# The last two slots of a gated cross-attention kernel written out, with their gate products split

**Trace summary.** How to read it: one execution, slowest core, us unless ns; L and a number is a source line. 1 busy time by engine, 2 the same in 40 slices (tenths; PEclk the granted TensorE clock), 3 DMA queues, 4 the chain that set the end, 5 groups by cost and what they waited for, 6 DMA issues and landing times.

```text
span 494.4 us, 12113 instructions
## 1 busy us (share of the span) xinstructions
PE 454.2 (92%) x3273; PEld 392.1 (79%) x3273; DVE 465.7 (94%) x3394; ACT 312.8 (63%) x664; POOL 325.3 (66%) x440
## 2 busy tenths in 40 slices
PE   7878859999999999999999999999999999889891
PEld 4546648888888888889889888888888989789891
DVE  4799999999999999999999999999999999975595
ACT  3585547686766567575758666656757575635653
POOL 5978455867677868585876767786858484728200
PEclk9965879999999999999999999999999999979997
DMA  8920000000000000000000000000000000000234
GB/s 281 307 70 1 1 2 2 0 3 2 2 1 3 2 2 0 2 3 2 1 2 3 2 2 1 1 3 1 3 1 3 1 2 2 1 1 2 87 110 145
DMA packets 12883, 13.06 MB, mean 26 GB/s; under 512 B 1168, under 2 KB 12688, under 8 KB 12816
## 3 DMA queue, kind: packets, MB, share of 16 engines
q1 hardware_dynamic: 12384, 12.25, 7.7%
q10 hardware_dynamic: 432, 0.05, 0.1%
HBM read 8.10 MB, written 4.19 MB: 25 GB/s over the span
## 4 chain that ended last, share of the span: by engine, by line
DVE 84%; PE 9%; issue 2%; POOL 2%; ACT 1%; DMA 1%; SPq 0%; POOLq 0%; ACTq 0%; DVEq 0%
DVE top L631 27%; DVE neg L637 21%; DVE kept L637 20%; DVE negmin L672 8%; PE s_ps L1207 2%; PE g_ps L1207 2%; DVE st L661 2%; DVE st L555 2%; DVE rden L687 1%; DMA hpre<-w_attn_dram 1%; PE c_ps L1317 1%; PE pt_ps L1169 1%; PE pt_ps L1207 1%; DVE xres L725 1%; DVE hpre L718 1%
## 5 line engine op out<-in xcount | busy, mean ns | idle before, releaser
L631 DVE MAX8 top<-neg 128x8 f32<-128x77 f32 x1024 | 150.1, 225 | 0.1
L637 DVE MATCH_REPLACE8 neg<-top,neg 128x77 f32<-128x77 f32 x512 | 108.0, 226 | 0.0
L637 DVE MATCH_REPLACE8 kept<-top,neg 128x77 f32<-128x77 f32 x512 | 107.0, 224 | 0.1
L427 POOL TENSOR_TENSOR neg<-neg,negmin 128x1232 f32<-128x1232 f32 x31 | 69.8, 2250 | 49.3 <-DVE negmin L672 49.3
L1317 PE MATMUL c_ps<-vbd,probT 128*128 128x51 f32 (+2 forms) x640 | 77.1, 278 | 0.0
L1317 PEld LDWEIGHTS c_ps<-vbd,probT 128*128 128x128 f32 (+1 forms) x640 | 76.0, 196 | 0.4
L878 ACT ACTIVATE probT<-pt_ps,escale 128x512 f32<-128x512 f32 x64 | 44.3, 696 | 35.7 <-PE pt_ps L1169 35.7
L1169 PE MATMUL pt_ps<-ident,kept 128*128 128x128 f32 x320 | 48.9, 285 | 10.3 <-ACT kept L943 7.8
L1262 PE MATMUL s_ps<-kbd,qT 64*128 64x154 f32 (+2 forms) x320 | 55.6, 400 | 0.0
L1010 ACT ACTIVATE ctxnT<-o_ps 128x256 f32<-128x256 f32 x32 | 12.3, 383 | 62.7 <-PE o_ps L1338 62.7
L1262 PEld LDWEIGHTS s_ps<-kbd,qT 64*128 64x128 f32 (+1 forms) x320 | 33.9, 193 | 19.8 <-issue 14.8
(11 more groups left out here) (225 smaller groups left out, 1155.8 us busy)
## 6 DMA issues: line engine op xcount, KB each, us to landing
xres<-x_dram SPq DMA_DIRECT2D x16, 256.0 KB, 4.7
out_dram<-xres SPq DMA_DIRECT2D x16, 256.0 KB, 2.2
hpre<-w_ffn_dram SPq DMA_DIRECT2D x1, 2048.0 KB, 12.1
hpre<-w_attn_dram SPq DMA_DIRECT2D x2, 256.0 KB, 4.6
brow<-brows_dram SPq DMA_DIRECT2D x1, 384.0 KB, 5.6
hpre<-ctxT_dram SPq DMA_DIRECT2D x1, 308.0 KB, 3.4
wa<-w_attn_dram SPq DMA_DIRECT2D x1, 256.0 KB, 4.9
wa<-w_attn_dram SPq DMA_DIRECT2D x8, 32.0 KB, 5.5
```

What stands on the lines that cost most here:

```text
L427: nc.gpsimd.tensor_tensor(neg[:, v], neg[:, v], negmin[:, v].rearrange("p (h o) -> p h o", o=1) .broadcast_to([P, H, NK]), ALU.add).then_i ...
L631: done = nc.vector.max(top[:, h], neg[:, u, h])
L637: done = nc.vector.match_replace(dst[:, u, h], top[:, h], neg[:, u, h], -BIG)
```

**Starting point.**

| what | value |
|---|---|
| median of 3 runs | 495.62 us (495.53 to 500.07) |
| the profiled execution's own time | 496.13 us |
| its span in the profile | 494.4 us |
| busy, share of the span | PE 92%, DVE 94%, ACT 63%, POOL 66% |
| chain that ended last, of the whole span | DVE 84%, PE 9% |
| granted TensorE clock, 430 to 440 us | 0.72 of full |
| granted TensorE clock, 440 to 445 us | 0.89 of full |
| granted TensorE clock, 445 to 485 us | 1.00 of full |
| PE busy, 450 to 485 us | 32.4 of 35 us |
| DVE busy, 450 to 485 us | 23.3 of 35 us |

**Task.**

```python
x = x + tanh(g_xattn) * attention(layernorm(x), ctx)   # scores, top 64 of 77, softmax, @ wo
y = layernorm(x)
def step(c, xt):                                       # c: 1024 x 256, 4 steps
    ft = sigmoid(xt @ wf.T + c @ uf.T + bf)
    it = sigmoid(xt @ wi.T + c @ ui.T + bi)
    gt = tanh(xt @ wc.T + c @ uc.T + bc)
    return ft * c + it * gt
c_final = scan(step, in_c, y)
h = tanh(y @ wo.T + c_final @ uo.T + bo)
x = x + tanh(g_ffn) * h
```

**Change tried.** Only the last three half-slots and the end differ; everything before slot (15, 0) is as it was.

- In slot (15, 0) TensorE also does the second gate of pair 13, one half ahead of the output projection of tile 29, one half behind it. It stood in slot (15, 1).
- Slot (15, 1) and what follows are written out for each engine. The gates of pair 14 are done as `old_products` (state's part) and `new_products` (input's part), and the state's part comes before the input's transposed rows are there. Pair 14's inputs lie in `last_yTh` and `last_yTl`, pair 15's in `yTh` and `yTl` (the other way round before).
- Pair 15's gates go to the banks `c_ps`, `o_ps` and `s_ps[0]` (before: `g_ps`, `pt_ps[1]`, `s_ps[0]`); `out_state(1)` goes to `pt_ps[1]` (before: `o_ps`).
- `bias_rows` and the elementwise work of GpSimd stand elsewhere in their order, and so do the steps of ACT and DVE.
- The last block of the output: bias, input's part and state's part of pair 15 are all summed in `pt_ps[0]`, and ACT takes its tanh from there. Before, input's part was copied to `hpre` by ACT, and DVE added state's part. `out_state(3)` is done twice, once for pairs 3, 7 and 11, once for pair 15.

```diff
         def gate_bank(k, g):
...
             if isinstance(k, int) and k == IT - 1:
-                return (g_ps[:], pt_ps[1][:], s_ps[:, 0])[g]
+                return (c_ps[:], o_ps[:], s_ps[:, 0])[g]
...
         def state_bank(j):
-            return (g_ps[:], o_ps[:], s_ps[:, 2], s_ps[:, 1])[j]
+            return (g_ps[:], pt_ps[1][:], s_ps[:, 2], s_ps[:, 1])[j]
...
@@ block.gpsimd
-            pipeline(pool, slot, FIRST, IT, BEGIN, END)
+            pipeline(pool, slot, FIRST, IT - 1, BEGIN, END)
+            slot(IT - 1, 0)
+            residual(T - 3)
+            deviation(T - 3)
             bias_rows()
-            slot(IT, 0)
-            inverse_deviation(T - 1, mv2, ve2, rs2, nm2, ln2_var, ln2_eps, rs2_in, rstd2, yhat_in)
+            pool.wait_ge(yT_in, IT - 1)
+            nc.gpsimd.tensor_tensor(last_yTl[:], yT[:], last_yTh[:].bitcast(F32), ALU.subtract).then_inc(yTl_in, 1)
+            divide(T - 2, 0)
+            input_gate(IT - 3)
+            input_part_of(IT - 3)
+            new_state(IT - 3)
+            state_low(IT - 1)
+            residual(T - 2)
+            deviation(T - 2)
+            divide(T - 1, 1)
+            deviation(T - 1)
...
@@ block.vector
-            add_state(3, 3)
             finish(3, 2)
             finish(3, 3)
...
@@ block.scalar
+            magnitudes(T - 1, 1)
+            attention(T - 2)
+            gate(IT - 3, 3)
+            exps(IT, 0, (0, 1))
+            last_high(1)
+            exps(IT, 0, (2,))
+            act.wait_ge(state_in, IB + IT - 2)
+            gate(IT - 2, 0)
+            second_norm(T - 2, 0)
+            context(T - 1)
+            tanhs(0, (0, 1))
+            turned_context(T - 1, 1)
             tanhs(0, (2, 3))
...
             gate(IT - 2, 1)
+            gate(IT - 2, 2)
+            second_norm(T - 1, 1)
...
-            act.wait_ge(out_in_ps, 2)
-            nc.scalar.activation(hpre[:, IT - 1].rearrange("p u d -> p (u d)"), pt_ps[0][:], ACT.Copy
-                                 ).then_inc(last_h_copied, 1)
             tanhs(3, range(B))
...
@@ block.tensor
+                if u == 0 and slot_is(i, IT - 1):
+                    pe.wait_ge(gate_done, 4 * k + 1)
+                    gate(k, 1, (0,))
...
+                    project(t - 1, 1 - u)
+                if u == 0 and slot_is(i, IT - 1):
+                    gate(k, 1, (1,))
...
-            pipeline(pe, slot, FIRST + 1, IT, BEGIN, END)
-            slot(IT, 0)
...
+            pipeline(pe, slot, FIRST + 1, IT - 1, BEGIN, END)
+            slot(IT - 1, 0)
+            before, last_k = IT - 2, IT - 1
+            pe.wait_ge(mag_in, T - 1)
+            transposes(T - 2, 1, (0,))
+            pe.wait_ge(raw_in, T - 1)
+            pe.wait_ge(state_l_in, IT - 1)
+            old_products(before, 0)
+            transposes(T - 2, 1, (1, 2))
+            old_products(before, 1)
+            pe.wait_ge(probT_in, 3 * (T - 2) + 2)
+            turn_yhat(before)
+            context(IT - 1, 1)
+            pe.wait_ge(gate_done, 4 * (IT - 3) + 2)
+            gate(IT - 3, 2, (0, 1))
+            turn_context(T - 2, 0)
+            old_products(before, 2)
+            project(T - 2, 0)
+            pe.wait_ge(ctxs_in, T - 1)
+            out_input(c_ps, yTh, yTl).then_inc(gate_ps, 1)
+
+            pe.wait_ge(mag_in, T)
+            pe.wait_ge(yT_in, IT - 1)
+            transposes(T - 1, 0, (0, 1))
+            out_state(0).then_inc(u_ps, 1)
+            transposes(T - 1, 0, (2,))
+            pe.wait_ge(yTl_in, IT - 1)
+            new_products(before, 0, last_yTh, last_yTl).then_inc(gate_ps, 1)
+            context(IT, 0)
+            out_state(1).then_inc(u_ps, 1)
+            turn_context(T - 1, 1)
+            new_products(before, 1, last_yTh, last_yTl, (0,))
+            project(T - 1, 1)
+            new_products(before, 1, last_yTh, last_yTl, (1,)).then_inc(gate_ps, 1)
+            new_products(before, 2, last_yTh, last_yTl).then_inc(gate_ps, 1)
+
+            pe.wait_ge(state_l_in, IT)
+            pe.wait_ge(ctxs_in, T)
+            old_products(last_k, 0)
             turn_yhat(last_k)
-            gate(last_k - 1, 2, (0, 1))
-            out_state(1)
...
+            pe.wait_ge(last_x2_in, 1)
+            pe.wait_ge(ctxT_in, T)
+            old_products(last_k, 1)
+            pe.wait_ge(gate_done, 4 * before + 1)
+            old_products(last_k, 2).then_inc(last_parts, 1)
             pe.wait_ge(last_yTh_in, 1)
             pe.wait_ge(last_yTl_in, 1)
...
+            new_products(last_k, 0, yTh, yTl).then_inc(last_gate_ps, 1)
+            new_products(last_k, 1, yTh, yTl).then_inc(last_gate_ps, 1)
+            out_state(2).then_inc(u_ps, 1)
+            new_products(last_k, 2, yTh, yTl).then_inc(last_gate_ps, 1)
+            bias_row(pt_ps[0][:])
+            out_input(pt_ps[0], yTh, yTl, start=False, skip_group_check=True).then_inc(out_in_ps, 1)
             pe.wait_ge(sum_in, 3 * B - 1)
...
+            out_input(state_bank(2), last_yTh, last_yTl, start=False, skip_group_check=True).then_inc(out_in_ps, 1)
+            out_state(3).then_inc(u_ps, 1)
+            out_state(3, pt_ps[0]).then_inc(last_u_ps, 1)
```

More of the change, by code:

```diff
@@ L462, in slot @@
                     set_up_state()
-                if u == 0 and there(i - 2, IT) and not slot_is(i, IT):
+                if u == 0 and there(i - 2, IT):
                     old_part_of(i - 2)
@@ L680, in slot @@
                     largest(top2, u, range(CUT + 2, H)).then_inc(top2_in, 1)
-                if u == 0 and slot_is(i, IT):
-                    for b in range(B):
-                        add_state(0, b)
                 if there(t - 1):
@@ L757, in _ @@
             pipeline(dve, slot, FIRST, IT, BEGIN, END)
-            slot(IT, 0)
+            state_low(0)
+            dve.wait_ge(x2_in, T - 1)
+            dve.wait_ge(rstd2, T - 2)
+            nc.vector.bn_stats(st2[:], xres[:, T - 2]).then_inc(ln2_stat, 1)
+            dve.wait_ge(ln2_stat, T - 1)
+            nc.vector.bn_aggr(mv2[:], st2[:]).then_inc(ln2_var, 1)
+            add_state(0, 0)
+            add_state(0, 1)
+            state_low(1)
+            add_state(0, 2)
+            add_state(0, 3)
+            twice_old_part(0)
+            dve.wait_ge(ctxs_in, T)
+            dve.wait_ge(ctxn_in, T - 1)
+            nc.vector.reciprocal(rden[:], ctxs[:].rearrange("p (h d) -> p h d", d=DH + 1)[:, :, DH]
+                                 ).then_inc(rden_in, 1)
             finish(0, 0)
@@ L773, in _ @@
             dve.wait_ge(rstd2, T)
[L774 to L777, removed]
+            for b in range(B):
+                add_state(1, b)
             dve.wait_ge(last_yTh_in, 1)
-            nc.vector.tensor_tensor(last_yTl[:].rearrange("p k u n -> p (k u n)"), pt_ps[0][:],
-                                    last_yTh[:].rearrange("p k u n -> p (k u n)").bitcast(F32), ALU.subtract
+            nc.vector.tensor_tensor(yTl[:].rearrange("p k u n -> p (k u n)"), pt_ps[0][:],
+                                    yTh[:].rearrange("p k u n -> p (k u n)").bitcast(F32), ALU.subtract
                                     ).then_inc(last_yTl_in, 1)
             twice_state(0)
+            finish(0, 2)
             state_low(2)
[L784 to L787, removed]
+            finish(0, 3)
+            finish(1, 0)
+            finish(1, 1)
+            twice_old_part(1)
+            finish(1, 2)
             for b in range(B - 1):
                 add_state(2, b)
-            twice_old_part(1)
+            finish(1, 3)
+            twice_state(1)
             finish(2, 0)
+            state_low(3)
             finish(2, 1)
-            twice_state(1)
-            state_low(3)
             finish(2, 2)
@@ L923, in tanhs @@
                     if k == IT - 2:
-                        act.wait_ge(out_in_ps, 1)
+                        act.wait_ge(out_in_ps, 2)
                         h = state_bank(j)
+                    elif k == IT - 1:
+                        act.wait_ge(last_u_ps, 1)
+                        h = pt_ps[0][:]
                     else:
@@ L1000, in slot @@
                     state_high(i - 1)
-                if u == 0 and there(k, IT) and not slot_is(i, IT):
+                if u == 0 and there(k, IT):
                     at_least(act, state_in, IB + k)
                     gate(k, 0)
-                if u == 0 and slot_is(i, IT):
-                    tanhs(0, (0, 1))
                 if there(t - 1):
@@ L1013, in slot @@
                     gate(k, 2)
-                if u == 0 and slot_is(i, IT):
-                    at_least(act, state_in, IB + k)
-                    gate(k, 0)
                 if u == 0 and there(i + 1, IT):
@@ L1071, in _, with attention @@
             turned(2)
-            pipeline(act, slot, FIRST, IT, BEGIN, END)
-            slot(IT, 0)
-            tanhs(0, (2, 3))
[L1077 to L1081, removed]
+            def attention(s):
+                at_least(act, x2_in, s)
+                at_least(act, attn_ps, s + 1)
```

(116 more changed lines are left out.)

36 lines of the change are left out of this document (9 added, 27 removed).

**Estimate beforehand.** VectorE's last top 64 was taken to bound the kernel to about 448 us, TensorE from 450 to 485 us. Gains of 2.9 + 2.4 + 0.8 + 0.6 = 6.7 us gave 488.8 us, range 485.8 to 493.5 us.

**Effect.** Change in run time: -1.1%.

The changed kernel took 492.3 us (median of 5 runs, 489.74 to 493.94), the kernel before 497.26 us (5 runs, 495.53 to 500.07). The ratio is 0.9894 with a 95% interval of 0.9858 to 0.993: 1.1% faster, by 5.3 us of 497.26, and between 3.5 and 7.1 us by the interval. The profiled execution of the changed kernel took 493.94 us, with a span of 492.2 us.

The account below looks back on a forecast made before the run.

Parts of the forecast that it names:

- Pauses around the projection, and the low clock behind them: Around tile 29's projection: filling TensorE's pauses keeps full clock for the 24 matmuls behind, 2.9 instead of 5.25 us, worth 2.4 us.
- Moving a gate of 2.9 us out of the later work: Pair 13's second gate, put into the pauses around tile 29's projection, takes 2.9 us out of TensorE's later work.
- the state's part of pair 14: Pair 14's gates: these parts need nothing late, so TensorE can run on through to 448 us; no gain of its own given.
- VectorE's last top 64: Up to about 448 us this sets the pace; from 450 to 485 us TensorE does.
- The pause ahead of the last projection: TensorE's wait of 0.76 us there is covered by half a gate, counted as 0.8 us.
- The addition taken out of the closing chain: At the end, one addition of 0.61 us leaves VectorE's last chain, counted as 0.6 us.
- The second copy of the state's products: Last state products done a second time, 1.4 us, beside VectorE at no cost.
- My likeliest case: Whole kernel faster by over 1%, chance 0.74.
- The rival that did not come: Tile 31's projection to transposed rows, about 5 us, opens as a pause, clock falls (2.4 us): about 496 us; no separate chance.

**Why the prediction was right, and where its sum was off.**

**The main cause of the outcome.** In the kernel before, TensorE bounds the last 50 us, and the change gives it something to do while it would wait. Two parts do this, and neither does it alone. Counted from tile 29's context division to the end, the kernel before took 63.8 us and the changed one 57.5 us. With only the second gate of pair 13 moved into the pauses around the projection of tile 29 it took 61.1 us. With the whole change but that move it took 62.7 us. With the whole change but the split of pair 14's gates (state's part early, input's part late) it took 64.8 us. The whole is worth 6.3 us; of these, 2.6 us are fewer pauses (4.9 us down to 2.3), 2.6 us are clock, and 0.3 us come from the last block of the output. For the remaining 0.8 us no run gives a cause. The experiment without the split keeps the order that was made for it; in the old order, with the gate moved and the bias rows prepared earlier, 60.5 us are reached without a split, so split and order together bring at most 3.0 us more. Which part of that is the split's and which the new order's of GpSimd, ScalarE and VectorE, no run separates.

**Pauses around the projection, and the low clock behind them: right.** I had said that products put there would keep TensorE at full clock, worth 2.4 us. Dummy products in the same pauses of the kernel before, which take no work away, shortened the closing stretch by 2.6 us; the granted clock over 430 to 440 us went from 0.72 to 1.00 (2.4 GHz), and the 24 products behind from 5.25 to 2.9 us. The Trainium skill, "TensorE: Matmul & The Clock Gate", section "What's actually happening", says "the default state is throttled, and activity releases the throttle". The runs agree: products of zeros, whose result nobody reads, held the clock at 1.00.

**Moving a gate of 2.9 us out of the later work: right in the changed kernel, wrong as a term of its own.** I added 2.9 us for the move and 2.4 us for the clock, as if either stood by itself. Moved alone it gave 2.7 us in all, as much as the dummy products, because TensorE then stood waiting further on: 0.40 us for exponentials, 0.49 us for a context division and 1.12 us for the bias rows. What turned the 2.9 us into time was the state's part of pair 14, in the order written for it: 36 products that need nothing late. I had named it in half a sentence and given it no price. It has one: without it the changed kernel, otherwise left as it is, is 7.3 us longer, since pauses of 0.73 and 2.09 us open, the clock falls to 0.50 and stays low for about ten us. I had also said that VectorE's last top 64 sets the pace up to about 448 us. The chain that ended last does not bear that out: in the kernel before it leaves VectorE's top 64 at 430.1 us and runs mostly over TensorE from there, with ScalarE and GpSimd between, while the last top 64 goes on beside it until 448.2 us. So it was TensorE's own pauses and low clock that held the work up, and filling them is what gave room.

**The pause ahead of the last projection: that one closed, another opened.** I had counted 0.8 us for it. The pause of 0.76 us is indeed gone, but the one ahead of the context transposes of the last tile grew from 0.19 to 0.78 us. TensorE has no less to do between the context products and those transposes (13 products instead of 12). It is the division by GpSimd that comes later: it starts 0.71 us after VectorE begins the reciprocal instead of 0.40 us, and takes 1.05 us instead of 0.62.

**The addition taken out of the closing chain: half of its size.** I had counted 0.6 us. With the last block put back as before, the closing stretch is 0.3 us longer, for in the changed kernel VectorE waits for ScalarE's tanh in the time that it gained. The second copy of the state's products costs nothing to be seen, as forecast.

**The sum.** Forecast 6.7 us, found 6.3 us in the two traces. The order is right, one term too many (the closed pause) and one too large (the addition), and two of the terms are not independent of a third part that I did not price. That the total comes out within 0.4 us is partly luck: without that third part the terms of 2.9 and 2.4 us are not reached.

**The absolute time: off by the base, not by the change.** I forecast 488.8 us and 492.3 us were measured, inside the range of 485.8 to 493.5 us but near its upper end. I had subtracted the gain from 495.62 us, a median of three runs (less 6.7 us that is 488.9, a tenth more than I wrote); with more runs the kernel before stands at 497.26 us (5 runs) and at 497.05 us (26 runs). The gain by medians is 5.0 us, by the ratio 5.3 us with an interval of 3.5 to 7.1 us. My likeliest case, faster by over 1%, fits the measured 1.1%, but the interval of 0.7 to 1.4% holds the boundary.

**The rival that did not come.** I had named 496 us for the case that TensorE waits for the second layernorm between the projection of tile 31, the last, and its transposed rows, and that the clock falls with it. That way took 4.65 us (463.59 to 468.24 us), close to the 5 us I had named, and TensorE had gate products for all of it: there is no pause. The same kind of pause did appear one pair earlier, at pair 14's transposed rows. In the changed kernel it is 0.22 us; where the split is undone it is 2.09 us, the granted clock falls to 0.50 in it, and the time is 498.56 us. So the mechanism is real at that place, and the split is what kept it away; at the place that I had named no run opened it.

**What to carry to other kernels.**

Where TensorE waits for a chain of the other engines, look for products whose operands are there already (here the state's part of a gate that is summed in PSUM anyway), and put them into each pause in turn: filling one pause alone won back the clock (2.7 us), but the products moved there only turned into waits further on. Price a pause of TensorE with what the clock does behind it: here 2.3 us of pauses around one projection cost another 2.6 us of slow products. When the set-up of a kernel scatters by as much as the gain looked for or by a large part of it (here up to 4.6 us against 6.3), measure the changed stretch from an instruction that both kernels share, and do not subtract two spans.

**What the runs showed of the hardware that was not expected.**

**Set-up falls into two groups, whatever the kernel.** The anchor, which lies behind nothing that any of these edits touches, came at 430.0 to 430.7 us in five of the eight profiled executions and at 433.0 to 434.7 us in three. In the three late ones the first eight products took 3.68 to 3.95 us, in the five early ones 2.35 us each time. The chain of the set-up with the last block put back (late) and with pair 14's gates not split (early) reads, one after the other:

```profile
1.82 4.42 DMA hpre<-w_attn_dram
6.28 3.95 PE s_ps L1194 x8
```

```profile
1.82 4.42 DMA hpre<-w_attn_dram
6.28 2.35 PE s_ps L1190 x8
```

The weights landed at the same time in both, so a late load is not needed for the slow products. They make 1.6 of the 2.5 us by which these two anchors differ; the rest comes before the first context division, and from there on nothing changes. The granted clock is recorded as 0.50 during the slow products in two of the late executions (8 to 11 us in the changed kernel), but as 1.00 in the third, the one with the last block put back, so it doesn't explain all three. What decides which of the two groups it is, no run here isolates. It makes some 3 us of scatter, half of the gain that was to be measured. It can also weight a median: the changed kernel's fastest run of five (489.74 us) has a span of 488.0 us, which less the closing stretch of 57.5 us puts its anchor at 430.5 us, with the early ones; the other four, with spans of 490.3 to 492.2 us, come out at 432.8 to 434.7 us, with the late ones. That is an estimate: only one of the five runs has a trace.

**GpSimd and VectorE slowed each other.** The context division takes 0.61 to 0.62 us 31 times, and 1.05 us in the last tile of the changed kernel, where VectorE's sums of two SBUF tensors had begun 0.2 us before it. In all four kernels with the new order of VectorE it is 1.04 or 1.05 us in that tile; in the four with the old order, where VectorE's sum starts about 1.1 us after the division, it is 0.62 us. The changed kernel:

```profile
461.26 1.78 DVE L737 SCALAR_TENSOR_TENSOR xres<-hpre,tg,xres 128x512 f32<-128x512 f32 x2 [0.27 <-ACT hpre L960]
461.45 1.05 POOL L376 TENSOR_TENSOR ctxn<-ctxs,rden 128x256 f32<-128x256 f32 x1 [3.04 <-DVE rden L786]
```

The other way round, in the kernel before, the same sum of VectorE took 1.34 us instead of 0.75 while a subtraction of GpSimd (1.27 us, from 458.69 us) ran. The Trainium skill, "SBUF — State Buffer", section "SBUF: two separate sides", says that the two engines share a pair of ports as an exclusive lock, held for the whole instruction, which a VectorE operation with two SBUF inputs also takes. Both rows agree with it. No run changed the overlap alone, so that the lock is the cause is read from the durations and not shown. It would also account for the pause of 0.78 us that opened in the changed kernel, and VectorE was idle for 1.7 us behind the two sums; whether placing them later gains anything was not tried.
